# Cross-attention on one core: loads and stores cut into halves that alternate, with x and out laid chunk by chunk

## The chip, the cores and the metric

The kernel runs on one core of a Trainium2 chip. The metric is the device time of the whole program in microseconds; lower is better.

## The reference

Per batch: scores against the context, a softmax over the context rows, the weighted sum of the context rows, and x added. There are 64 batches; x is 512 x 512 and the context 77 x 512 in each, all in float32.

```
x:        (64, 512, 512)      ctx_1024: (64, 77, 512)
scores  = einsum('brd,bfd->brf', x, ctx)
weights = softmax(scores, axis=-1)
out     = x + einsum('brf,bfd->brd', weights, ctx)
```

## The kernel before

The host turns x so that d lies on the 128 partitions. A batch is one tile of 128 partitions: 2048 values of x (4 row tiles t, 4 chunks c of d, 128 rows r, in the order t c r) and 308 of the context, padded to 2368 values, so 9472 B a partition. One transfer of 1184 KB loads a batch into one of ten slots `xc_sb` (UNROLL = 10); batch 0 is loaded in five pieces (L159, L162) so that work can start early. The result is added into x in its slot and stored from there, 8192 B a partition, in one transfer of 1024 KB (L177). Only the last two batches are stored chunk by chunk (L168).

Each engine runs a software pipeline over the batches, written out by hand with semaphores. In step t of each engine:

- TensorE (L300): transposes the context of batch t-1 (L273), computes the scores of batch t (L263, 64 matmuls), transposes the probabilities of t-1 (L283), and multiplies for batch t-2 (L296, 8 matmuls). Before the scores it waits for the batch's load, `x_loaded` (L254).
- ScalarE: the exponentials of t (L349), copies out of PSUM for t-1 and t (L319).
- VectorE: the maximum of t (L402), low parts (L382), the reciprocal (L410), and the four adds of batch t-2, one for each chunk of d (L377), each of which raises `chunk_added`.
- GpSimd: the probabilities of t (L220) and the context columns of t+1 (L205, L206); it waits for the load of t+1 first (L227).
- SyncE (L170) issues every transfer, all on one queue: the store of batch t-2, once `chunk_added` says that all its four chunks are done (L176), and then the load of batch t+5 (AHEAD = 5) into the slot that batch t-5 had, once `stored` says that the store of t-5 has landed (L181). The first ten loads are issued ahead of all steps.

So load b lets the scores of b run; the same step's adds finish batch b-2, whose store frees the slot for load b+8.

Of the kernel before, what the change touches and what calls it, by code (L numbers as in the profile page):

```python
# [35 lines left out]
F32 = mybir.dt.float32  # L36
# [5 lines left out]
P = 128  # L42
UNROLL = 10
Q = 32
H = 64
AHEAD = UNROLL - 5
DMA = 16
WARM = 12
KEYS = 77
LINE = 64  # L50


# [10 lines left out]


def cross_attention(nc, xcT, outT):
    B, _, T, C, _ = outT.shape
    K, W = KEYS, xcT.shape[2]
    R = T * P
    Z = K - Q
    assert 2 * Q < K < 3 * Q and K + Z <= P and R == C * P  # L70
    assert UNROLL % 2 == 0 and 2 < AHEAD and C * R * 4 <= 4 * 2048

# [5 lines left out]
    with ExitStack() as stack:  # L78
        def sbuf(name, shape, dtype=F32):
            return stack.enter_context(nc.sbuf_tensor(name, shape, dtype))  # L80

        def psum(name, shape):
            return stack.enter_context(nc.psum_tensor(name, shape, F32))

        def semaphore(name):
            return stack.enter_context(nc.semaphore(name))


        xc_sb = [sbuf(f"xc_sb{s}", [P, W]) for s in range(UNROLL)]
        x_sb = [slot[:, 0:T * R].rearrange("p (t c r) -> p t c r", t=T, c=C) for slot in xc_sb]  # L90
        ctxT_sb = [slot[:, T * R:T * R + C * K].rearrange("p (c k) -> p c k", c=C) for slot in xc_sb]
        identity = sbuf("identity", [P, P])
        ones = sbuf("ones", [P, 512], F32R)
# [7 lines left out]

        pT = [[sbuf(f"pT{s}_{n}", [P, R], F32R) for n in range(2)] for s in range(2)]
        ctx = [[sbuf(f"ctx{s}_{n}", [P, C * P], F32R) for n in range(2)] for s in range(2)]

        scores = [psum(f"scores{s}", [P, 512]) for s in range(2)]
        pT_ps = psum("pT_ps", [P, 512])
        ctx_ps = psum("ctx_ps", [P, 512])
        context = [psum(f"context{c}", [P, R]) for c in range(C)]

        x_loaded = [semaphore(f"x_loaded{s}") for s in range(UNROLL)]  # L110
        first_ctx_loaded = semaphore("first_ctx_loaded")
        first_loaded = [None] + [semaphore(f"first_loaded{t}") for t in range(1, T)]
        stored = [semaphore(f"stored{s}") for s in range(UNROLL)]
# [20 lines left out]
        context_ready = semaphore("context_ready")  # L134
        chunk_added = semaphore("chunk_added")

        def tiles(bank):
            return bank[:, 0:T * K].rearrange("p (t k) -> p t k", t=T)

        def steps(engine, step, end, peel=PEEL, rounds=ROUNDS):  # L140

            for t in range(peel):
                step(0, t)
            with engine.Fori(0, rounds) as i:
                for u in range(UNROLL):
                    step(i, peel + u)
            for t in range(peel + rounds * UNROLL, end):
                step(0, t)
# [2 lines left out]

        @block.sync
        def _(sp):
            def load(b):
                if b.offset > 0:
                    sp.dma_start(xc_sb[b.slot][:], xcT[b.index]).then_inc(x_loaded[b.slot], DMA)
                    return

                sp.dma_start(xc_sb[0][:, T * R:W], xcT[0, :, T * R:W]).then_inc(first_ctx_loaded, DMA)  # L159
                for t in range(T):  # L160
                    rows = slice(t * R, t * R + R)
                    sp.dma_start(xc_sb[0][:, rows], xcT[0, :, rows]).then_inc(first_loaded[t] if t else x_loaded[0], DMA)  # L162

            def store_by_chunk(b):

                for c in range(C):
                    sp.wait_ge(chunk_added, b.index * C + c + 1)
                    sp.dma_start(outT[b.index, :, :, c], x_sb[b.slot][:, :, c]).then_inc(stored[b.slot], DMA)  # L168

            def step(i, t):  # L170
                if t >= B:
                    store_by_chunk(Batch(i, t - 2))
                elif t >= 2:
                    b = Batch(i, t - 2)

                    sp.wait_ge(chunk_added, b.index * C + C)  # L176
                    sp.dma_start(outT[b.index], x_sb[b.slot][:]).then_inc(stored[b.slot], DMA)  # L177
                if UNROLL <= t + AHEAD < B:
                    b = Batch(i, t + AHEAD)

                    sp.wait_ge(stored[b.slot], b.round * DMA)  # L181
                    load(b)

            for t in range(UNROLL):
                load(Batch(0, t))

            steps(sp, step, peel=PEEL + UNROLL, rounds=ROUNDS - 2, end=B + 2)

            for s in range(UNROLL):
                by_chunk = s in ((B - 2) % UNROLL, (B - 1) % UNROLL)  # L190
                stores = len(range(s, B, UNROLL)) + (C - 1 if by_chunk else 0)
                sp.wait_ge(stored[s], stores * DMA)

        @block.gpsimd
        def _(pool):
            nc.gpsimd.memset(identity[:], 0.0).then_inc(identity_zeroed, 1)

            pool.wait_ge(identity_zeroed, 1)
            nc.gpsimd.affine_select(out=identity[:], in_=identity[:], compare_op=ALU.not_equal, fill=1.0,
                                    base=0, pattern=[[-1, P]], channel_multiplier=1).then_inc(identity_ready, 1)  # L200

            def arrange_ctx(b):

                cols, source = ctx_cols[b.parity], ctxT_sb[b.slot]
                nc.gpsimd.tensor_copy(cols[:, :, 0:K], source[:])  # L205
                nc.gpsimd.tensor_copy(cols[:, :, K:K + Z], source[:, :, Q:K]).then_inc(ctx_cols_ready, 1)  # L206

            def wait_for_sums(b):
                if b.offset >= 2:

                    pool.wait_ge(probs_turned, b.index - 1)

                pool.wait_ge(inv_sum_ready, b.index + 1)

            def normalise(b):

                scale = inv_sum[b.parity][:].unsqueeze(2)
                for cols, keys in ((slice(0, K), slice(0, K)), (slice(K, K + Z), slice(Q, K))):
                    source = exps[b.parity][:, :, keys]
                    last = nc.gpsimd.tensor_tensor(probs[b.parity][:, :, cols], source,  # L220
                                                   scale.to_broadcast(list(source.shape)), ALU.mult)
                last.then_inc(probs_ready, 1)

            def step(i, t):

                b = Batch(i, t + 1)
                pool.wait_ge(x_loaded[b.slot], b.round * DMA + DMA)  # L227
                if t >= 1:
                    pool.wait_ge(ctx_turned, b.index - 1)
                wait_for_sums(Batch(i, t))  # L230
                normalise(Batch(i, t))
                arrange_ctx(b)

            pool.wait_ge(first_ctx_loaded, DMA)
            arrange_ctx(Batch(0, 0))
            steps(pool, step, end=B - 1)
            wait_for_sums(Batch(0, B - 1))
            normalise(Batch(0, B - 1))

        @block.tensor  # L240
        def _(pe):
# [9 lines left out]
            def score(b):  # L251
                if b.offset == 0:
                    pe.wait_ge(first_ctx_loaded, DMA)
                pe.wait_ge(x_loaded[b.slot], b.round * DMA + DMA)  # L254
                if b.offset >= 2:

                    pe.wait_ge(exps_ready, b.index - 1)
                for t in range(T):
                    if b.offset == 0 and t > 0:
                        pe.wait_ge(first_loaded[t], DMA)  # L260
                    for c in range(C):
                        for h in (slice(0, H), slice(H, P)):
                            last = nc.tensor.matmul(tiles(scores[b.parity])[h, t, :], x_sb[b.slot][:, t, c, h],  # L263
                                                    ctxT_sb[b.slot][:, c, :], start=(c == 0), stop=(c == C - 1))
                last.then_inc(scores_ready, 1)

# [99 lines left out]
        def _(dve):  # L366

            nc.vector.memset(ones[:].bitcast(F32), 1.0).then_inc(ones_ready, 1)  # L368
            for s in range(2):
                for tile in (probs[s][:, :, K + Z:P], ctx_cols[s][:, :, K + Z:P], ctx[s][1][2 * Q:3 * Q, :].bitcast(F32)):  # L370
                    nc.vector.memset(tile, 0.0).then_inc(pads_zeroed, 1)

            def add(b, c):

                dve.wait_ge(context_ready, b.index * C + c + 1)
                x = x_sb[b.slot][:, :, c, :]
                nc.vector.tensor_tensor(x, context[c][:].rearrange("p (t r) -> p t r", t=T), x,  # L377
                                        ALU.add).then_inc(chunk_added, 1)

# [51 lines left out]
            for c in range(2):  # L431
                add(Batch(0, B - 2), c)
# [34 lines left out]
```

## Time and profile before

| | us |
|---|---|
| median of 3 runs | 364.63 (364.18 to 364.69) |
| the profiled execution's own time | 364.36 |
| its span, first to last instruction | 362.6 |
| TensorE, matmuls busy | 339.7 (94%) |
| VectorE busy | 277.4 (77%) |
| ScalarE busy | 268.1 (74%) |
| GpSimd busy | 116.9 (32%) |
| TensorE's granted clock, mean | 0.993 of full speed |

The page cuts the span into 40 slices of some 9 us. A digit is an engine's busy share in tenths; the row DMA is the mean busy share of the 16 DMA engines, and GB/s what they moved together. A transfer counts as landed when the last of its engines has finished its part. The chain of waits is followed back from the end: at each step to what released it.

### The profile page before, as it was taken

The page shows a single profiled execution, that of the slowest core. Times are in us where ns is not written, and L with a number is a line of the kernel's source. Part 1 is how long each engine was busy: PE and PEld are TensorE (multiplying, and loading weights), DVE is VectorE, ACT ScalarE, POOL GpSimd, SP SyncE. Part 2 cuts the span into 40 slices and gives each one's busy share as a digit, 9 for nine tenths or more (in the row PEclk, how much of TensorE's full clock was granted, in tenths as well). Part 3 has the DMA queues.
Part 4 walks back from the last instruction along what each step waited for, and adds up shares of the span by engine and source line. Part 5 has one row for each costly group of instructions (what it writes and reads, how often), then busy time and mean ns, then how long its engine had stood idle before and what let it go on. Part 6 is the DMA issues. An engine that isn't in the chain of part 4 may idle for free.

```text
span 362.6 us, 13706 instructions
## 1 busy us (share of the span) xinstructions
PE 339.7 (94%) x5132; PEld 294.1 (81%) x5132; DVE 277.4 (77%) x519; ACT 268.1 (74%) x833; POOL 116.9 (32%) x262
## 2 busy tenths in 40 slices
PE   8799999999999999999999999999999999999972
PEld 6688888888888888888888887787877878778751
DVE  1388888888888888888888877778778787787873
ACT  1687788778777877787778777768677686776860
POOL 1332343244324432432344234242332432424320
PEclk9999999999999999999999999999999999999997
DMA  7999999999999999999999999999999999997367
GB/s 262 422 424 418 419 413 423 424 425 426 426 432 424 426 425 431 423 426 429 428 428 425 429 425 428 424 428 425 425 425 420 408 412 395 404 402 326 153 249 231
DMA packets 22959, 144.91 MB, mean 400 GB/s; under 512 B 2208, under 2 KB 6432, under 8 KB 6944
## 3 DMA queue, kind: packets, MB, share of 16 engines
q1 hardware_dynamic: 22944, 144.71, 96.6%
q8 instruction: 9, 0.15, 0.2%
q14 instruction: 6, 0.05, 0.0%
HBM read 77.59 MB, written 67.11 MB: 399 GB/s over the span
## 4 chain that ended last, share of the span: by engine, by line
PE 57%; DMA 34%; ACT 3%; DVE 2%; issue 1%; SPq 1%; ACTq 0%; DVEq 0%
PE scores L263 26%; PE context L296 19%; DMA xc_sb<-xcT 18%; DMA outT<-xc_sb 16%; PE pT_ps L283 7%; PE ctx_ps L273 4%; ACT exps L349 2%; DVE xc_sb L377 2%; ACT pT L319 1%; DVE pT L382 1%; SPq L162 0%; ACTq L78 0%; DVEq L78 0%; SPq L159 0%; DVE inv_sum L410 0%
## 5 line engine op out<-in xcount | busy, mean ns | idle before, releaser
L319 ACT ACTIVATE pT<-pT_ps 96x512 fp32r<-96x512 f32 (+2 forms) x192 | 113.5, 591 | 73.8 <-PE pT_ps L283 71.6
L377 DVE TENSOR_TENSOR xc_sb<-context,xc_sb 128x512 f32<-128x512 f32 x256 | 164.6, 685 | 0.1
L263 PE MATMUL scores<-xc_sb 128*64 128x77 f32 x4096 | 152.3, 231 | 10.8 <-DMA xc_sb<-xcT 10.8
L263 PEld LDWEIGHTS scores<-xc_sb 128*64 128x64 f32 x4096 | 142.3, 136 | 23.6 <-DMA xc_sb<-xcT 16.8
L220 POOL TENSOR_TENSOR probs<-exps,inv_sum 128x308 f32<-128x308 f32 (+1 forms) x128 | 73.6, 597 | 230.2 <-DVE inv_sum L410 138.2
L296 PE MATMUL context<-pT,ctx 128*128 128x512 f32 x512 | 134.2, 404 | 0.8 <-issue 0.8
L296 PEld LDWEIGHTS context<-pT,ctx 128*128 128x128 f32 x512 | 91.4, 189 | 17.8 <-issue 1.2
L349 ACT ACTIVATE exps<-scores,neg_max 128x77 f32<-128x77 f32 x256 | 78.3, 317 | 7.5 <-DVE neg_max L402 7.5
L402 DVE TENSOR_REDUCE neg_max<-scores 128x4 f32<-128x308 f32 x64 | 30.6, 479 | 68.4 <-PE scores L263 68.4
L319 ACT ACTIVATE ctx<-ctx_ps 128x512 fp32r<-128x512 f32 (+1 forms) x128 | 75.7, 591 | 2.3
L349 ACT ACTIVATION_READ_ACCUMULATOR exps<-scores,neg_max 128x1 f32 x256 | 51.0, 199 | 0.0
L382 DVE TENSOR_TENSOR pT<-pT_ps,pT 77x512 fp32r<-77x512 f32 x64 | 43.3, 677 | 1.1 <-ACT pT L319 1.0
L382 DVE TENSOR_TENSOR ctx<-ctx_ps,ctx 77x512 fp32r<-77x512 f32 x64 | 43.3, 677 | 0.7 <-ACT ctx L319 0.7
L283 PE MATMUL pT_ps<-identity,probs 128*128 128x128 f32 x256 | 41.9, 286 | 2.0 <-DVE pT L382 2.0
L273 PEld LDWEIGHTS ctx_ps<-identity,ctx_cols 128*128 128x128 f32 x256 | 31.7, 140 | 9.4 <-issue 0.9
L273 PE MATMUL ctx_ps<-identity,ctx_cols 128*128 128x128 f32 x256 | 38.6, 273 | 0.7 <-DVE ctx L382 0.7
L283 PEld LDWEIGHTS pT_ps<-identity,probs 128*128 128x128 f32 x256 | 26.7, 140 | 7.7 <-POOL probs L220 1.9
L205 POOL COPY ctx_cols<-xc_sb 128x308 f32<-128x308 f32 x64 | 28.6, 447 | 1.7 <-DMA xc_sb<-xcT 1.7
L206 POOL COPY ctx_cols<-xc_sb 128x180 f32<-128x180 f32 x64 | 21.8, 341 | 0.0
L410 DVE RECIPROCAL inv_sum<-row_sum 128x4 f32<-128x4 f32 x64 | 11.4, 178 | 7.9 <-ACT exps L349 2.8
L245 PE MATMUL context<-ones 128*128 128x512 f32 x12 | 5.2, 617 | 1.5 <-DVE ones L368 1.5
L245 PEld LDWEIGHTS context<-ones 128*128 128x128 f32 x12 | 3.8, 327 | 2.4 <-DVE ones L368 1.5
(11 smaller groups left out, 3.9 us busy)
## 6 DMA issues: line engine op xcount, KB each, us to landing
xc_sb<-xcT SPq DMA_DIRECT2D x63, 1184.0 KB, 17.7
outT<-xc_sb SPq DMA_DIRECT2D x62, 1024.0 KB, 15.3
outT<-xc_sb SPq DMA_DIRECT2D x8, 256.0 KB, 3.9
xc_sb<-xcT SPq DMA_DIRECT2D x4, 256.0 KB, 3.9
xc_sb<-xcT SPq DMA_DIRECT2D x1, 160.0 KB, 2.3
```

The costliest lines, as they stand in the source:

```text
L205: nc.gpsimd.tensor_copy(cols[:, :, 0:K], source[:])
L206: nc.gpsimd.tensor_copy(cols[:, :, K:K + Z], source[:, :, Q:K]).then_inc(ctx_cols_ready, 1)
L220: last = nc.gpsimd.tensor_tensor(probs[b.parity][:, :, cols], source, scale.to_broadcast(list(source.shape)), ALU.mult)
L263: last = nc.tensor.matmul(tiles(scores[b.parity])[h, t, :], x_sb[b.slot][:, t, c, h], ctxT_sb[b.slot][:, c, :], start=(c == 0), stop=(c == ...
L273: last = nc.tensor.transpose(ctx_ps[:, c * P:(c + 1) * P], ctx_cols[b.parity][:, c, :], identity[:])
L283: last = nc.tensor.transpose(pT_ps[:, t * P:(t + 1) * P], probs[b.parity][:, t, :], identity[:])
L296: last = nc.tensor.matmul(context[c][:], ctx[b.parity][n][:, c * P:(c + 1) * P], pT[b.parity][n][:], start=(n == 0), stop=(n == 1))
L319: return nc.scalar.activation(out, in_, ACT.Copy)
L349: last = nc.scalar.activation(exps[s][:, r, :], tiles(scores[s])[:, r, :], ACT.Exp, bias=neg_max[s][:, r:r + 1], accum_out=row_sum[s][:, r ...
L377: nc.vector.tensor_tensor(x, context[c][:].rearrange("p (t r) -> p t r", t=T), x, ALU.add).then_inc(chunk_added, 1)
L382: return nc.vector.tensor_tensor(out, value, high.bitcast(F32), ALU.subtract)
L402: nc.vector.tensor_reduce(neg_max[b.parity][:], tiles(scores[b.parity]), AX.X, ALU.max, negate=True).then_inc(neg_max_ready, 1)
```

## The change

Batches 1 to 63 of x and of the output lie in the order c t r, so that each chunk of d is one contiguous run of 512 values in a partition, and half a batch (two chunks) one run of 1024. Batch 0 keeps the order t c r. Every load but batch 0's goes out as two transfers: values 0 to 1023 (4096 B a partition), and 1024 to 2367 (5376 B, with the second half of x and the context). Every store but the last two batches' goes out as two of 4096 B a partition. SyncE's step is now: first half of the store of t-2, once two of its chunks are added (for batch 0 once all four are); wait for the slot; first half of load t+5; second half of the store, once all four chunks are added; second half of the load. The waits for a load ask for both halves, and so does the wait for a free slot. The last two batches' chunk stores have one run of 2048 B a partition in place of four of 512 B. The matmuls, the adds and all else compute the same on the new view `x_sb(b)`.

```diff
+        def x_sb(b):
+            x = xc_sb[b.slot][:, 0:T * R]
+            if b.offset == 0:
+                return x.rearrange("p (t c r) -> p t c r", t=T, c=C)
+            return x.rearrange("p (c t r) -> p t c r", t=T, c=C)
...
+        def loaded(b):
+            return b.round * PARTS * DMA + (PARTS if b.slot else 1) * DMA
...
-            def load(b):
-                if b.offset > 0:
-                    sp.dma_start(xc_sb[b.slot][:], xcT[b.index]).then_inc(x_loaded[b.slot], DMA)
-                    return
+            def load(b, n):
+                part = slice(n * HALF, W if n else HALF)
+                sp.dma_start(xc_sb[b.slot][:, part], xcT[b.index, :, part]).then_inc(x_loaded[b.slot], DMA)
...
+            def store(b, n):
+                part = slice(n * HALF, n * HALF + HALF)
+
+                sp.wait_ge(chunk_added, b.index * C + (C if b.offset == 0 else C // PARTS * (n + 1)))
+                sp.dma_start(outT[b.index, :, part], xc_sb[b.slot][:, part]).then_inc(stored[b.slot], DMA)
+
             def store_by_chunk(b):
 
                 for c in range(C):
+                    part = slice(c * R, c * R + R)
                     sp.wait_ge(chunk_added, b.index * C + c + 1)
-                    sp.dma_start(outT[b.index, :, :, c], x_sb[b.slot][:, :, c]).then_inc(stored[b.slot], DMA)
+                    sp.dma_start(outT[b.index, :, part], xc_sb[b.slot][:, part]).then_inc(stored[b.slot], DMA)
 
             def step(i, t):
                 if t >= B:
                     store_by_chunk(Batch(i, t - 2))
-                elif t >= 2:
-                    b = Batch(i, t - 2)
-
-                    sp.wait_ge(chunk_added, b.index * C + C)
-                    sp.dma_start(outT[b.index], x_sb[b.slot][:]).then_inc(stored[b.slot], DMA)
-                if UNROLL <= t + AHEAD < B:
-                    b = Batch(i, t + AHEAD)
-
-                    sp.wait_ge(stored[b.slot], b.round * DMA)
-                    load(b)
+                    return
+                for n in range(PARTS):
+                    if t >= 2:
+                        store(Batch(i, t - 2), n)
+                    if UNROLL <= t + AHEAD < B:
+                        b = Batch(i, t + AHEAD)
+                        if n == 0:
+
+                            sp.wait_ge(stored[b.slot], b.round * PARTS * DMA)
+                        load(b, n)
```

On SyncE, near the end of the program (the last steps that still load, then the stores that are left), the order is this before. `outT<-xc_sb` is a store, `xc_sb<-xcT` a load, and the numbers are partitions x values.

```order
L177 DMA outT<-xc_sb 128x2048 [waits chunk_added]
L156 DMA xc_sb<-xcT 128x2368 [waits stored2]
L177 DMA outT<-xc_sb 128x2048 [waits chunk_added]
L156 DMA xc_sb<-xcT 128x2368 [waits stored3]
L177 DMA outT<-xc_sb 128x2048 [waits chunk_added] x5
L168 DMA outT<-xc_sb 512x1x128 [waits chunk_added] x8
```

The same place after the change:

```order
L181 DMA outT<-xc_sb 128x1024 [waits chunk_added]
L169 DMA xc_sb<-xcT 128x1024 [waits stored2]
L181 DMA outT<-xc_sb 128x1024 [waits chunk_added]
L169 DMA xc_sb<-xcT 128x1344
L181 DMA outT<-xc_sb 128x1024 [waits chunk_added]
L169 DMA xc_sb<-xcT 128x1024 [waits stored3]
L181 DMA outT<-xc_sb 128x1024 [waits chunk_added]
L169 DMA xc_sb<-xcT 128x1344
L181 DMA outT<-xc_sb 128x1024 [waits chunk_added] x10
L188 DMA outT<-xc_sb 128x512 [waits chunk_added] x8
```

Each whole store and each whole load has become two; the second half of the store now stands behind the wait for the slot and the first half of the load, and the five whole stores ahead of the chunk stores are ten halves.

## Rows read from the trace of the kernel before

**Rows 1.** The page: span, busy time by engine, DMA share and rate by slice
```profile
span 362.6 us, 13706 instructions
...
PE 339.7 (94%) x5132; PEld 294.1 (81%) x5132; DVE 277.4 (77%) x519; ACT 268.1 (74%) x833; POOL 116.9 (32%) x262
...
PE   8799999999999999999999999999999999999972
...
DMA  7999999999999999999999999999999999997367
GB/s 262 422 424 418 419 413 423 424 425 426 426 432 424 426 425 431 423 426 429 428 428 425 429 425 428 424 428 425 425 425 420 408 412 395 404 402 326 153 249 231
```

**Rows 2.** The chain that ended last: start us, length us, what
```profile
3.08 8.04 DMA xc_sb<-xcT
...
187.14 2.31 PE scores L263 x64
...
192.33 2.31 PE scores L263 x64
...
207.91 2.31 PE scores L263 x64
...
213.39 0.69 DVE xc_sb L377
214.24 18.80 DMA outT<-xc_sb
233.21 19.62 DMA xc_sb<-xcT
252.88 2.38 PE scores L263 x64
...
323.44 19.70 DMA xc_sb<-xcT
343.18 2.38 PE scores L263 x64
...
356.30 0.60 DVE xc_sb L377
```

**Rows 3.** Windows: length, busy by engine, PEclk, DMA share, GB/s
```profile
220.00:280.00 60.00, 56.07 (x852) 48.49 (x849) 45.25 (x85) 43.73 (x139) 19.01 (x43) 1.00 1.01 425
...
335.00:340.00 5.00, 4.62 (x77) 3.96 (x76) 3.70 (x8) 4.11 (x13) 1.81 (x4) 1.00 0.42 174
...
358.00:360.00 2.00, 0.00 (x0) 0.00 (x0) 0.00 (x0) 0.00 (x0) 0.00 (x0) 0.50 1.00 290
```

**Rows 4.** Waits: who waited for whom: us in total, times, longest us
```profile
SPq L156 <- DMA outT<-xc_sb: 35.8, 22, 1.9
...
PE scores L263 <- DMA xc_sb<-xcT: 10.8, 25, 1.6
```

**Rows 5.** The page: packets, and issues with KB each and us to landing
```profile
DMA packets 22959, 144.91 MB, mean 400 GB/s; under 512 B 2208, under 2 KB 6432, under 8 KB 6944
...
xc_sb<-xcT SPq DMA_DIRECT2D x63, 1184.0 KB, 17.7
outT<-xc_sb SPq DMA_DIRECT2D x62, 1024.0 KB, 15.3
...
xc_sb<-xcT SPq DMA_DIRECT2D x1, 160.0 KB, 2.3
```

**Rows 6.** DMA, 240 to 280 us: queue, packets, MB, share of 16 engines
```profile
q1 hardware_dynamic: 2162, 16.99, 101.1%
```

**Rows 7.** SyncE's timeline late in the kernel: start us, us, what it issued
```profile
259.28 0.34 SPq L177 DMA_DIRECT2D outT<-xc_sb  x1
261.49 0.35 SPq L156 DMA_DIRECT2D xc_sb<-xcT  x1
...
326.93 22.81 SPq L177 DMA_DIRECT2D outT<-xc_sb  x5
```

More of the change, by code:

```diff
@@ L49 @@
 KEYS = 77
+TILES = 4
+CHUNKS = 4
+PARTS = 2
 LINE = 64
@@ L65, in cross_attention @@
 def cross_attention(nc, xcT, outT):
-    B, _, T, C, _ = outT.shape
-    K, W = KEYS, xcT.shape[2]
+    B, _, W = xcT.shape
+    K, T, C = KEYS, TILES, CHUNKS
     R = T * P
+    HALF = T * R // 2
     Z = K - Q
@@ L89, in cross_attention @@
         xc_sb = [sbuf(f"xc_sb{s}", [P, W]) for s in range(UNROLL)]
-        x_sb = [slot[:, 0:T * R].rearrange("p (t c r) -> p t c r", t=T, c=C) for slot in xc_sb]
+        def x_sb(b):
[3 more added lines that the diff above has]
+            return x.rearrange("p (c t r) -> p t c r", t=T, c=C)
         ctxT_sb = [slot[:, T * R:T * R + C * K].rearrange("p (c k) -> p c k", c=C) for slot in xc_sb]
@@ L153, in _, with load_first @@
         def _(sp):
-            def load(b):
-                if b.offset > 0:
-                    sp.dma_start(xc_sb[b.slot][:], xcT[b.index]).then_inc(x_loaded[b.slot], DMA)
-                    return
+            def load(b, n):
+                part = slice(n * HALF, W if n else HALF)
+                sp.dma_start(xc_sb[b.slot][:, part], xcT[b.index, :, part]).then_inc(x_loaded[b.slot], DMA)
+            def load_first():
                 sp.dma_start(xc_sb[0][:, T * R:W], xcT[0, :, T * R:W]).then_inc(first_ctx_loaded, DMA)
@@ L172, in step @@
                     store_by_chunk(Batch(i, t - 2))
-                elif t >= 2:
-                    b = Batch(i, t - 2)
-                    sp.wait_ge(chunk_added, b.index * C + C)
-                    sp.dma_start(outT[b.index], x_sb[b.slot][:]).then_inc(stored[b.slot], DMA)
-                if UNROLL <= t + AHEAD < B:
-                    b = Batch(i, t + AHEAD)
-                    sp.wait_ge(stored[b.slot], b.round * DMA)
-                    load(b)
-            for t in range(UNROLL):
-                load(Batch(0, t))
+                    return
[7 more added lines that the diff above has]
+                        load(b, n)
+            load_first()
+            for t in range(1, UNROLL):
+                for n in range(PARTS):
+                    load(Batch(0, t), n)
             steps(sp, step, peel=PEEL + UNROLL, rounds=ROUNDS - 2, end=B + 2)
@@ L190, in _ @@
                 by_chunk = s in ((B - 2) % UNROLL, (B - 1) % UNROLL)
-                stores = len(range(s, B, UNROLL)) + (C - 1 if by_chunk else 0)
+                stores = len(range(s, B, UNROLL)) * PARTS + (C - PARTS if by_chunk else 0)
                 sp.wait_ge(stored[s], stores * DMA)
@@ L226, in step @@
                 b = Batch(i, t + 1)
-                pool.wait_ge(x_loaded[b.slot], b.round * DMA + DMA)
+                pool.wait_ge(x_loaded[b.slot], loaded(b))
                 if t >= 1:
@@ L253, in score @@
                     pe.wait_ge(first_ctx_loaded, DMA)
-                pe.wait_ge(x_loaded[b.slot], b.round * DMA + DMA)
+                pe.wait_ge(x_loaded[b.slot], loaded(b))
                 if b.offset >= 2:
@@ L262, in score @@
                         for h in (slice(0, H), slice(H, P)):
-                            last = nc.tensor.matmul(tiles(scores[b.parity])[h, t, :], x_sb[b.slot][:, t, c, h],
+                            last = nc.tensor.matmul(tiles(scores[b.parity])[h, t, :], x_sb(b)[:, t, c, h],
                                                     ctxT_sb[b.slot][:, c, :], start=(c == 0), stop=(c == C - 1))
@@ L375, in add @@
                 dve.wait_ge(context_ready, b.index * C + c + 1)
-                x = x_sb[b.slot][:, :, c, :]
+                x = x_sb(b)[:, :, c, :]
                 nc.vector.tensor_tensor(x, context[c][:].rearrange("p (t r) -> p t r", t=T), x,
@@ L448 @@
     T = R // P
-    xT = np.asarray(x).reshape(B, T, P, C, P).transpose(0, 4, 1, 3, 2).reshape(B, P, R * C)
+    x5 = np.asarray(x).reshape(B, T, P, C, P)
+    xT = x5.transpose(0, 4, 3, 1, 2).reshape(B, P, R * C).copy()
+    xT[0] = x5[0].transpose(3, 0, 2, 1).reshape(P, R * C)
     ctxT = np.asarray(ctx_1024).reshape(B, K, C, P).transpose(0, 3, 2, 1).reshape(B, P, C * K)
-    assert K == KEYS
+    assert K == KEYS and T == TILES and C == CHUNKS
     W = -(-(R * C + C * K) // LINE) * LINE
@@ L461 @@
     xcT_dram = nc.dram_tensor("xcT", xcT.shape, F32, kind="ExternalInput").ap()
-    outT_dram = nc.dram_tensor("outT", (B, P, T, C, P), F32, kind="ExternalOutput").ap()
+    outT_dram = nc.dram_tensor("outT", (B, P, R * C), F32, kind="ExternalOutput").ap()
     cross_attention(nc, xcT_dram, outT_dram)
@@ L465 @@
     outT = result.results[0]["outT"]
-    return np.ascontiguousarray(outT.transpose(0, 2, 4, 3, 1)).reshape(B, R, D)
+    out = outT.reshape(B, P, C, T, P).transpose(0, 3, 4, 2, 1).reshape(B, R, D).copy()
+    out[0] = outT[0].reshape(P, T, C, P).transpose(1, 3, 2, 0).reshape(R, D)
+    return out
```

## The prediction

> **What bounds the kernel now.** I read the page's slices first, then the chain of waits, then the DMA figures by window. The slices show TensorE and the DMA engines both at 9 tenths or more almost throughout [rows 1], so shares alone do not name the bound. The chain does. Up to about 210 us it runs on TensorE alone: one batch's scores start at 187.14, the next at 192.33, 5.19 us apart [rows 2] (the last so paced, batch 39's, start at 207.91). From 214.24 on it is a loop of transfers: a store takes 18.80 us from issue to landing, the load that waits for its slot 19.62 us, then the scores start, and about 6.4 us later (252.88 to 259.28 [rows 2, 7]) the next store of the loop is issued. One turn lasts 45.1 us (the loads of the loop are issued at 233.21 and 323.44, two turns apart) [rows 2]. By the code, load b lets score b run, that step frees store b-2, and the slot of b-2 takes load b+8, so a turn is eight batches and a batch takes 5.64 us there. TensorE waits for loads 25 times, and SyncE waits 22 times for a store to free a slot [rows 4].
>
> Why 5.64? One batch moves 1184 + 1024 KB [rows 5], which is 2.261 MB, and between 220 and 280 us the queue moved 425 GB/s at share 1.01 [rows 3]: 5.32 us. The other 0.32 us shows in the tail. Load 63 is issued at 323.44 and lands at 343.14 [rows 2], yet between 335 and 340 us the 16 engines together are busy for only 0.42 of the time, at 174 GB/s [rows 3]. So most of them have nothing left while the load is still outstanding: **one or a few of the engines straggle**. A transfer has landed only when its slowest engine is done, so the straggler paces the loop with 5.64 us a batch, and it is never without work: it has more than three batches queued (19 us to landing against 5.64). In the first 210 us it builds up the lag behind the slack of the ten loads issued ahead.
>
> So what counts is the total work of the straggler's queue from the first load to the last store; when a transfer is issued counts only in the tail.
>
> **The change, part by part.** *More transfers.* 63 loads become 126 (512 and 672 KB), 62 whole stores become 124 (512 KB). The bytes stay. A transfer of 128 rows gives each engine 8 packets and one small packet for the semaphore: 138 transfers, 138 x 16 = 2208 packets under 512 B, as the page counts, and a row of 9472 or 8192 B is one packet [rows 5]. So each added transfer adds 9 packets to each engine.
>
> What is a packet worth beside its bytes? No row shows 4 KB packets, so I bound it. In the last chunk stores the packets are 512 B: 290 GB/s at share 1.00 [rows 3] is 0.904 us for 256 KB, that is 33 packets and 16,384 B an engine. In the bulk 5.320 us hold 18 packets and 141,312 B an engine. Two equations in cost a and rate r: 8.625 x 0.904 - 5.320 = 2.477 = 266.6 a, so a = 9.3 ns and r = 27.4 B/ns. This is the upper end. For the lower: the fastest slice of the page moved 432 GB/s [rows 1]; if that were the rate with no cost per packet, 141,312 B would take 5.234 us and the other 0.087 us, over 18 packets, are 4.8 ns. The records of the bulk overlap (101.1% of the engines' time [rows 6]), 3 ns a packet, which speaks for less than 9.3. I take 6.5 ns: 58 ns per added transfer (ends 43 and 84).
>
> Ahead of the landing of load 63 stand 63 added load halves and 57 added store halves (batches 0 to 56). 120 x 0.058 = **+7.0 us** (5.2 to 10.1), all on the path, because the straggler is never idle.
>
> *The straggler itself.* Its surplus was 0.32 us a batch. I take it as tied to the bytes, which stay the same: 0. The bounds come with the rivals.
>
> The Trainium skill, page "DMA: Bandwidth & Descriptors", section "Why small descriptors are slow (HBM only)", speaks against this change too, but more mildly: a fixed overhead of about 3 cycles a packet. With the 850 MHz of its section on where 436 GB/s comes from, that is an estimate of 3.5 ns, below my lower end; the term would be 120 x 9 x 3.5 ns = 3.8 us. The rows of this trace give 4.8 at least, so I stay with the rows.
>
> *Stores that start after two of four adds, and a load between them.* A half is issued about 1.4 us earlier, two adds of 0.69 [rows 2]. It joins 19 us of queued work, so it lands no sooner: 0. SyncE issues two more transfers a step, at about 0.35 us each, in a step of 5.64: covered, with 4 us to spare. The wait for a free slot (35.8 us in all, 1.9 at most [rows 4]) now has the second store half queued behind it. In the row pairs the load goes out 2.2 us after its store (issued at 259.28 and 261.49 [rows 7]), so that half is issued up to some 2 us later than now, again into a full queue: 0. If the queue were not full, each would cost up to 2 us a batch. TensorE and GpSimd still wait for both halves, so the first half's early landing gives nothing. The slot wait asks for both halves too.
>
> *Layout.* The adds read and write one run of 512 instead of four of 128; VectorE is busy 77% [rows 1] and not on the path before the tail: 0, and at most 0.2 us over the last adds, either way.
>
> *The tail.* The last two batches' chunk stores become 2 KB packets, 8 an engine and not 32: 24 x 6.5 ns = 0.16 us less each, 8 of them, 1.3 us, or by 9.3 ns 1.8 us. They start only after the straggler has worked off the stores of batches 57 to 61, issued from 326.93 on [rows 7]; those have five added halves: +0.3. Last add to the end is 362.6 - 356.9 = 5.7 us now [rows 1, 2], and a 160 KB transfer on an empty queue landed in 2.3 [rows 5], so up to 3 us could go if no engine lagged. I take -1.0 in all for the tail with the five halves in it (ends -2.5 and +0.5).
>
> **Sum**, against the profiled execution: 364.36 + 7.0 - 1.0 = **370.4 us**. The median, 364.63, stands 0.27 above it; I leave that, and say 370.5.
>
> **Rivals.**
> 1. *Alternation relieves the straggler* (faster). If its surplus comes from long runs of one direction, runs of half the length could cut it. Whole lag now: 63 loads and 57 stores are 136.2 MB, 320 us at 425 GB/s. Load 1 lands at 11.1 [rows 2] and is 2.9 us of that, so the stretch begins at about 8; the average engine would land load 63 near 328, the straggler does at 343: 15 us. Halved, that gives back 7.5: 370.4 - 7.5 = 362.9. It decides from 7 us on, where the packets' price is paid. Wholly gone, load 63 comes at 335 against 343, 8 less, and 2 less in the tail: 354.4. TensorE would allow it: score 40 starts at 213.1, and 23 more at 5.19 are 332.5. For it: the surplus exists and its cause is not in these rows. Against: it persists for 100 us at a steady cadence, and bytes do not change. Chance 0.17.
> 2. *The straggler's surplus goes with packets or transfers.* Then it doubles: 0.32 x 57 = 18 more, 389. Chance 0.10.
> 3. *No effect.* The packets' price vanishes in overlap on the straggler as well (0 to 2 us, less the tail's 1): 364.4. Chance 0.06.
>
> **Numbers.** Forecast 0.67, its own range 366 to 377 (ends of the packet price, the tail, and 3 us for the straggler's surplus). A measurement of this kernel can tell about 0.2% (0.7 us) from no change. Faster: 0.16, nearly all of rival 1; same 0.05, most of rival 3; slower 0.79. The range leaves out rival 2, the better half of rival 1 and the far ends: 362 to 378.
>
> **What would show it.** About 38,000 packets against 22,959, the same megabytes; GB/s in the middle slices down from 425 to about 417; SyncE's cadence in the late loop 5.64 + 2 x 0.058 = 5.75; loads waited for from before 213 us and load 63 landing near 350; the engines' share again low for some 15 us ahead of that. Wrong if the cadence stays or falls under 5.6 (rival 1), or passes 5.9 (rival 2), or if the DMA share drops in the middle, which would mean that the queue runs dry and SyncE's order matters after all.

## The result, and the profile after

The changed kernel takes 366.4 us in the median (365.9 to 366.77, 5 runs) against 364.63: the ratio is 1.0056, interval 1.0045 to 1.0066, so it is slower by 1.8 us between the medians and 2.0 by the ratio. The profiled execution took 365.9 us with a span of 364.1, against 364.36 and 362.6. The prediction was 370.5, slower by 5.9; the sign is right and the size wrong by a factor of about three.

The page of the changed kernel, the lines that answer to [rows 1] and [rows 5]:

```profile
span 364.1 us, 14043 instructions
...
PE 340.2 (93%) x5132; PEld 294.0 (81%) x5132; DVE 277.3 (76%) x519; ACT 268.1 (74%) x833; POOL 116.9 (32%) x262
...
GB/s 255 417 411 413 417 416 416 418 418 418 421 420 419 421 418 420 421 420 419 421 420 420 420 421 418 411 413 415 419 417 408 395 399 401 412 412 402 271 221 230
DMA packets 37888, 144.93 MB, mean 398 GB/s; under 512 B 4208, under 2 KB 4336, under 8 KB 37872
...
outT<-xc_sb SPq DMA_DIRECT2D x124, 512.0 KB, 11.0
xc_sb<-xcT SPq DMA_DIRECT2D x63, 672.0 KB, 16.6
xc_sb<-xcT SPq DMA_DIRECT2D x63, 512.0 KB, 8.9
```

The packets are 37,888 where about 38,000 were forecast, with the same megabytes. In the middle slices, 11 to 24, the rate is 418 to 421 GB/s, where 423 to 432 stood and 417 was expected. From slice 25 on it is lower, 411 to 419 and then some 400. The chain of the changed kernel, in order of time (start us, length us, what):

```profile
216.02 15.99 DMA outT<-xc_sb
...
232.79 15.98 DMA outT<-xc_sb
...
249.54 15.96 DMA outT<-xc_sb
...
266.27 15.96 DMA outT<-xc_sb
...
284.04 16.56 DMA xc_sb<-xcT
...
328.46 16.67 DMA xc_sb<-xcT
345.18 2.38 PE scores L285 x64
...
358.28 0.60 DVE xc_sb L399
```

From 216 to 282 us the loop is a new one: a store half lands, which ends SyncE's wait for the slot, and the store half behind that wait is issued. The store halves repeat every 16.75 us, three batches, so 5.58 us a batch, where [rows 2] gave 5.64. I had expected 5.75. The scores of batch 63 start at 345.18 and not at 343.18: 2.0 us later, where 7.0 were forecast. From the start of those scores to the end of the span are 18.9 us against 19.4: 0.5 us less, where 1.0 was forecast.

SyncE's waits, and its issues of stores by line (duration in ns: min/median/max), of the changed kernel:

```profile
SPq L181 <- DVE xc_sb L399: 89.2, 58, 3.8
SPq L169 <- DMA outT<-xc_sb: 34.8, 38, 2.0
```
```profile
L181 SPq DMA_DIRECT2D outT<-xc_sb x124: 332/528/3451, 21.6 to 351.4; - x124
```

The same line for the kernel before:

```profile
L177 SPq DMA_DIRECT2D outT<-xc_sb x62: 332/338/354, 21.9 to 349.4; - x62
```

Issuing a store takes up to 3.45 us now. The prediction had each issue at about 0.35 us. More transfers are outstanding at the start of an issue between 220 and 280 us (8 in the median, where before has 6), which may be why; no run here tests it.

**How the lag is read below.** The trace has a landing record for each of the 16 DMA engines in each transfer. For load b I take the last of them (when the load counts as landed) and the one of the median engine (of its last part); the difference is the lag of the slowest engine. "Late" is the last engine's time per batch between the landings of loads 40 and 60. "Second" is the last landing but one. These are worked out from the records, in us; load 63 is the last load:

```
kernel              load 63: last  second  median   lag    late us a batch
before                  343.1   331.6    328.5   14.6      5.65
changed                 345.1   342.2    334.6   10.6      5.58
whole                   342.7   331.4    328.2   14.5      5.65
pairs                   351.7   350.1    340.5   11.2      5.77
pairs_wait_first        349.7   348.1    339.0   10.7      5.74
loads_halved            346.8   345.1    333.6   13.2      5.70
stores_halved           359.3   358.2    355.5    3.9      5.88
store_load_store        359.1   359.0    355.4    3.7      5.89
quarters                356.8   354.4    350.5    6.3      5.74
reads_only              331.5   331.4    330.1    1.4      5.35
copy_whole              327.2   327.0    325.1    2.0      5.28
copy_alt                331.8   331.3    330.8    1.0      5.40
copy_pairs              333.4   332.5    331.2    2.2      5.40
copy_pe                 334.1   326.5    325.0    9.1      5.43
copy_dve                329.3   326.9    324.8    4.5      5.31
copy_act                327.5   326.8    325.2    2.3      5.28
copy_pool               327.5   327.1    325.1    2.4      5.31
copy_alt_pe             340.7   337.8    330.8    9.9      5.55
copy_pairs_pe           341.2   339.5    331.2    9.9      5.57
```

The row for before confirms what the prediction inferred: one engine lands its share 14.6 us after the median one, and no other is more than 3.1 us behind it. In the row of the changed kernel the median engine is 6.1 us later and the last one 2.0: the added packets cost every engine, but the slowest lost 4 us of its lag. A second engine, which was 3.1 us behind the median, is 7.6 behind it now. The records do not name the engines. The question is where the 4 us came from.

Load 40 dates it. It lands at 213.2 us before (median engine 204.9) and at 216.9 in the changed kernel (208.3). Ahead of it stand 74 added halves, 40 of loads and 34 of stores, which at the price found below, 0.044 us each, makes 3.3 us. The slowest engine is 3.7 us later for them, the median one 3.4. So up to here the slowest engine got no relief. It came after load 40: from there to load 63 the slowest engine took 128.2 us where before took 129.9, though 46 halves were added.

### The profile page after: what moved, and what is told of

It is laid out like the page before. It is cut to its first block, busy times and chain, and to the rows that moved or that the text cites. A ratio compares the mean times of both kernels' runs of the same rounds, so it can differ in the third digit from the quotient of the medians.

```text
span 364.1 us, 14043 instructions
## 1 busy us (share of the span) xinstructions
PE 340.2 (93%) x5132; PEld 294.0 (81%) x5132; DVE 277.3 (76%) x519; ACT 268.1 (74%) x833; POOL 116.9 (32%) x262
## 2 busy tenths in 40 slices
DMA packets 37888, 144.93 MB, mean 398 GB/s; under 512 B 4208, under 2 KB 4336, under 8 KB 37872
## 4 chain that ended last, share of the span: by engine, by line
DMA 60%; PE 29%; SPq 3%; DVE 3%; issue 2%; ACT 2%; DVEq 0%; ACTq 0%
DMA outT<-xc_sb 44%; DMA xc_sb<-xcT 16%; PE scores L285 14%; PE context L318 9%; PE pT_ps L305 4%; PE ctx_ps L295 2%; DVE xc_sb L399 2%; SPq L169 1%; ACT exps L371 1%; SPq L181 1%; ACT pT L341 1%; DVE pT L404 1%; SPq L175 0%; DVE ctx L404 0%; ACTq L82 0%
```

## The experiments

Theory A: alternation relieves the one slow engine, and the added transfers cost a little less than I took. Theory B: the packets are cheap and alternation does nothing. The first four kernels tell them apart.

**The layout alone.**

```diff
-PARTS = 2
+STORE_PARTS = 1
+LOAD_PARTS = 1
```

> The new layout and the contiguous chunk stores of the last two batches alone; loads and stores whole, as before. Theory A (alternation relieves the one slow DMA engine, and the added transfers cost about 0.032 us each): no relief and no price, only the tail, 0.5 to 1.5 us below before, about 363.6; late cadence 5.64 us a batch as before. Theory B (the packets are cheap and alternation does nothing; the slow engine's surplus goes with the length of a packet): the same here. A rival on the layout: if the order c t r itself cost something in the adds or the matmuls, it would come out at 364.6 or above.

Measured 363.67 us, ratio to before 0.9983 (0.9974 to 0.9992): the layout gains 0.6 us, most of it in the tail (load 63 lands 0.4 us earlier, and the span is 1.1 us shorter). The late cadence is that of before. It is the only version here that beats both kernels, by 0.17% and 0.7%.

**Halves in pairs.** The order on SyncE becomes store, store, wait, load, load.

```diff
-                for n in range(PARTS):
-                    if t >= 2:
-                        store(Batch(i, t - 2), n)
+                if t >= 2:
+                    for n in range(STORE_PARTS):
+                        store(Batch(i, t - 2), n)
...
+                    for n in range(LOAD_PARTS):
+                        load(b, n)
```

> The changed kernel with one edit: both halves of the store, then the wait, then both halves of the load; no alternation, the same packets. Theory A: the price of 120 added transfers stays and the relief goes, so some 2 us above the changed kernel, about 368.3, late cadence near 5.70. Theory B: no different from the changed kernel within 0.3 us, 366.4, cadence 5.58. Theory C (the second store half is held back by the slot wait and that costs time): 1 us or more below the changed kernel.

Measured 371.76 us, ratio 1.0202 (1.0189 to 1.0215). Same packets, same bytes, another order: 5.4 us above the changed kernel, more than twice what theory A said, and 7.5 above before. Theories B and C are out. The 370.5 forecast would have been near for this kernel, but by luck, as the next rows show. Windows of the pairs, then of the changed kernel (columns as in [rows 3]):

```profile
140.00:180.00 40.00, 37.63 (x588) 32.65 (x588) 31.68 (x59) 30.64 (x94) 13.45 (x30) 1.00 1.02 420
220.00:280.00 60.00, 54.52 (x853) 47.25 (x850) 43.68 (x82) 42.47 (x132) 19.31 (x44) 1.00 1.01 388
```
```profile
140.00:180.00 40.00, 38.80 (x625) 33.94 (x624) 31.81 (x59) 31.19 (x95) 14.43 (x32) 1.00 1.02 420
220.00:280.00 60.00, 56.40 (x862) 48.63 (x861) 46.68 (x87) 45.75 (x143) 19.71 (x44) 1.00 1.02 414
```

Both move 420 GB/s at first. Late in the run the pairs move 388 at share 1.01, so their packets take longer. Between 200 and 260 us those of 5376 B have a mean of 221 ns and 1.6% of them last over 600, against 207 ns and 0.1% in the changed kernel. The table says the same: the median engine lands load 63 5.9 us later than in the changed kernel, and the lag is hardly larger. The slowest engine is 2.3 us later at load 40, with the median engine at the same time within 0.2, and another 4.3 after it, while all are slow. So some 2 us of the difference between the two orders are the slow engine's by itself; the rest comes while packets stall on the others too. Which of the two causes the other there is not shown.

**Whole rows, alternating by partitions.**

```diff
-                sp.dma_start(xc_sb[b.slot][:, part], xcT[b.index, :, part]).then_inc(x_loaded[b.slot], DMA)
+                rows = slice(n * H, n * H + H)
+                sp.dma_start(xc_sb[b.slot][rows, :], xcT[b.index, rows, :]).then_inc(x_loaded[b.slot], DMA)
```

> Alternation with whole packets: a half is 64 of the 128 partitions with whole rows of 8192 or 9472 B, not half of each row. Only the semaphore packets are added. Theory A: relief without the price, near 1.5 to 2 us below the whole-transfer kernel, about 362; late cadence near 5.52. Theory B: like the whole-transfer kernel, within 0.5 us of it, cadence 5.64. If 64 partitions are served unevenly by the engines it is far slower than either.

This told nothing of alternation. The first four slices of its page, 11.5 us each, when only loads run, show why:

```profile
GB/s 225 231 224 226 275 375 356 415 421 418 421 425 417 368 374 357 322 313 302 300 303 302 305 302 303 302 303 301 302 300 299 304 299 303 302 302 307 250 217 266
```

Loads of 64 partitions run at 224 to 231 GB/s, about half of [rows 1]'s 422. The page is that of one execution, of 460.7 us; the seven spread from 386 to 461, and the three shortest have a ratio of 1.068 (1.062 to 1.074).

**Quarters.** `STORE_PARTS = LOAD_PARTS = 4`, alternating.

> Each load and store in four parts that alternate (packets of 2048 B, the last load part 3328 B). 360 more transfers ahead of the last landing than before, at 0.032 us each 11.5 us. Theory A: relief at least that of halves, so 364 + 11.5 - 3 = 372, DMA rate 409 GB/s in the middle. With my predicted price of 0.058 us a transfer it would be 382. Theory B: 374 to 376.

Measured 378.34, ratio 1.0388 (1.0374 to 1.0401): 6 us above theory A's number and below the 382 of my price. The last load came 13.7 us later than before for 360 more transfers, 38 ns each net. The lag stays near 5 to 6 us from load 25 on.

**Which half of the transfers, and which order.** The next three change `STORE_PARTS` and `LOAD_PARTS` apart, with one order more; the fourth takes the stores away.

> Stores in two halves, one right after the other, loads whole. 57 added transfers at the 0.045 us that the middle of the run without waits showed (5.28 to 5.37 us a batch with two added). Theory A (only alternation relieves the slow engine): whole-transfer kernel 363.7 + 2.6 = 366.3. Rival (shorter store transfers relieve it by themselves, in whatever order): 364.5 or less. Rival (the slow engine's surplus goes with the number of store packets): 368 or more.

Measured 381.1, ratio 1.0455 (1.044 to 1.0469): two of the three expectations failed, and the third (368 or more) has the number but not the reason, a slow engine's surplus. Here no single engine is to blame, the lag is 3.9 and the median engine lands load 63 27 us later than before. The rate is low throughout, as the window shows (columns as in [rows 3]):

```profile
220.00:280.00 60.00, 53.68 (x816) 46.36 (x813) 43.82 (x82) 41.88 (x131) 18.16 (x40) 1.00 0.99 387
```

387 GB/s at share 0.99: the packets themselves take longer. By the packet records, those of 9472 B have a mean of 400 ns between 200 and 260 us, with a median of 356, where before has a mean of 356; 8% of them last over 600 ns. Why whole loads stall beside halved stores, and not beside whole ones, stays open.

> Loads in two halves, one right after the other, stores whole. 63 added transfers at 0.045 us: 2.8. Theory A: 363.7 + 2.8 = 366.5. Rival (the surplus goes with store packets): the same here, and then the kernel with both in pairs (371.8) owes its other 5 us to the stores. Neither: 368 or more would put that on the loads.

Measured 367.49, ratio 1.0081 (1.0068 to 1.0095), 1 us above what theory A gave; the late cadence rose by 0.05 for one added transfer a batch. Two engines lag here, by 13.2 and 11.5 us.

The third has the order

```diff
+                    store(Batch(i, t - 2), 0)
...
+                    load(b, 0)
+                if t >= 2:
+                    store(Batch(i, t - 2), 1)
```

> The kernel with halved stores, in the order first store half, whole load, second store half. Theory A: the relief of alternation (5 us between the kernels in pairs and alternating) comes at least in half, so 2 to 4 us below the kernel with halved stores, 362.5 to 364.3, which would be at or under both kernels. Without theory A: as the kernel with halved stores, within 0.3 us.

Measured 380.95, ratio 1.0435 (1.0409 to 1.046): no different from the halved stores, the expectation of theory A failed. Since the stall of the loads bounds both, this says little of the slow engine, but it shows that alternation is no cure by itself.

```diff
-                sp.dma_start(outT[b.index, :, part], xc_sb[b.slot][:, part]).then_inc(stored[b.slot], DMA)
+                sp.dma_start(scratch[b.slot % 5][:], xcT[b.index, :, part]).then_inc(stored[b.slot], DMA)
```

> Leaves out the stores of batches 0 to 61: in the place of each goes a load of 1024 KB of the same batch's x into a spare tile of SBUF, so the queue carries the same bytes and packets and all are reads of HBM. Theory A, with the surplus in the stores: no engine straggles, the average and the last engine keep together, loads are early enough for TensorE, late steps at 5.3 us a batch or less, near 355 us. Rival (one engine is slow at whatever it does): 364 as before, late cadence 5.64.

Measured 354.08 us in one run. The lag is 1.4 us: beside the computation, **the slow engine is slow at stores only**. Its windows (columns as in [rows 3]) show no thinning ahead of load 63, which lands at 331.5 us, where [rows 3] has 0.42:

```profile
220.00:280.00 60.00, 60.00 (x912) 52.33 (x907) 49.57 (x92) 47.78 (x153) 19.98 (x44) 1.00 1.01 423
...
325.00:330.00 5.00, 5.00 (x81) 4.34 (x80) 4.12 (x9) 4.17 (x13) 1.81 (x4) 1.00 1.00 419
```

The packet records of before agree. Between 200 and 260 us its store packets of 8192 B have a mean of 311.4 ns and its load packets of 9472 B one of 356.3, where the copy without computation below has 309.0 and 356.0. Were the 2.4 ns of the stores all on one of the 16 engines, with its 8 packets, that is 2.4 x 16 x 8 = 0.31 us a batch, the surplus of the prediction.

**The transfers without the computation.** Theory E: the engine is slow at stores by itself. Theory D: what the compute engines do slows it. All blocks but SyncE's are taken out, and a store waits for a load in place of the adds:

```diff
-                sp.wait_ge(chunk_added, b.index * C + (C if b.offset == 0 else C // STORE_PARTS * (n + 1)))
...
+                if t >= 2:
+                    now = Batch(i, t)
+                    sp.wait_ge(x_loaded[now.slot], loaded(now))
```

> Leaves out all computation: SyncE alone, the transfers of the whole-transfer kernel in the same order on the same queue, each store waiting for the load of two batches later in place of the adds; x itself is stored. Theory E (the slow engine is slow at stores by itself): the last engine falls behind the average as with the computation, 15 us by the end of the loads, 5.65 us a batch late, about 355 to 360 us in all. Theory D (it is slowed by what the compute engines do in SBUF at the same time): no lag beyond the 1.5 us of the reads-only kernel, 5.3 us a batch, near 345 us.

> As the copy with whole transfers, computation left out, with the alternating halves of the changed kernel. Theory E with relief by alternation: late cadence 5.58, 2 to 3 us above the copy with whole transfers. Theory D: 5.37 to 5.40 a batch, no lag, 5 us above the copy with whole transfers.

> As the copy with alternating halves, computation left out, in the order store, store, load, load. Theory E with relief by alternation: late cadence 5.77, 5 us above the alternating copy. If it is no different from the alternating copy, what alternation saves has to do with the compute engines, or with when SyncE issues.

Measured 347.02, 352.02 and 353.13 us. Windows of the first two (here the columns after the length are GpSimd's busy time, clock, DMA share, GB/s):

```profile
220.00:280.00 60.00, 0.00 (x0) 1.00 1.01 428
```
```profile
220.00:280.00 60.00, 0.00 (x0) 1.00 1.02 421
```

The lag is 2.0, 1.0 and 2.2 us, against 14.6 in before and 10.6 and 11.2 in the kernels with these orders: **theory D**. The engine is slowed only with the computation beside it. And this is the clean price of the added transfers: 5.0 us in the time; by the rates, 2.261 MB at 428 and 421 GB/s are 5.28 and 5.37 us, so 0.044 us per added transfer, 4.9 ns a packet, and 120 of them are 5.3 us. Between the two orders there is 1.1 us here, not 5.4.

**The wait moved.** To see whether it is the moment of issue that helps, the pairs once more, with the wait for the slot ahead of both stores.

```diff
+                    sp.wait_ge(stored[b.slot], b.round * STORE_PARTS * DMA)
+                if t >= 2:
+                    for n in range(STORE_PARTS):
+                        store(Batch(i, t - 2), n)
```

> The kernel with halves in pairs, with the wait for a free slot moved ahead of both stores. The order in the queue is that of the pairs (371.8 us), the moment of issue is later for both stores, as it is for one of them in the changed kernel. If the order in the queue is what counts: 371.8 within 0.5. If it was the later issue of a store that helped the changed kernel: 369 or less. If waiting ahead of the stores costs time: 373 or more.

Measured 370.79, ratio 1.0185 (1.0159 to 1.0211), between two of the expectations. Moved in this way, the moment of issue is worth 1 us at most; the other 4.4 go with the order in the queue. (The kernel does not copy the changed kernel's moments of issue, so it does not settle them.)

**One compute engine at a time**, on constant tiles beside `copy_whole`. TensorE's block, for example:

```diff
+            with pe.Fori(0, 64) as i:
+                for t in range(T):
+                    for c in range(C):
+                        for h in (slice(0, H), slice(H, P)):
+                            nc.tensor.matmul(tiles(scores[0])[h, t, :], x[:, t, c, h], keys[:, c, :],
+                                             start=(c == 0), stop=(c == C - 1))
...
+                for c in range(C):
+                    nc.tensor.matmul(context[c][:], konst[:, 0:P], konst[:, 0:R], start=True, stop=True)
```

> Computation left out: the copy with whole transfers, and beside it TensorE alone running as many matmuls of the sizes of the scores, transposes and products, 64 times over, on a constant tile. If the slowing of one DMA engine's stores comes with TensorE (its reads of SBUF, or what its instructions cause): the last engine falls 10 us or more behind the average, late cadence above 5.5. If not: lag 2.0 us and 5.28 as in the copy.

> Computation left out: the copy with whole transfers, and beside it VectorE alone, 480 adds of PSUM and SBUF into SBUF of 128x512. If the slowing comes with VectorE's reads and writes: a growing lag, 5.5 a batch late. If not: 2.0 us and 5.28.

> Computation left out: the copy with whole transfers, and beside it ScalarE alone, 540 copies from PSUM to SBUF of 128x512. If the slowing comes with ScalarE's writes: a growing lag, 5.5 a batch late. If not: 2.0 us and 5.28.

> Computation left out: the copy with whole transfers, and beside it GpSimd alone, 700 copies of 128x308 in SBUF, some three times as dense as in the kernel. If the slowing comes with GpSimd: a growing lag, 5.5 a batch or more late. If not: 2.0 us and 5.28.

Times of one run each, in the order TensorE, VectorE, ScalarE, GpSimd: 446.18 (TensorE's own work), 349.07, 347.31 and 347.3 us. The lags are 9.1 us with TensorE, 4.5 with VectorE, 2.3 and 2.4 with the others, against 2.0. The expected 5.5 a batch came nowhere (5.43 and 5.31 at most), so neither alone gives the whole lag. TensorE's work is not quite the kernel's: its products here take 592 ns each where the kernel's take 404, so a round lasts 6.9 us. In the window of `copy_pe` the engines together still move what they moved in `copy_whole`, while near the landing of load 63, at 334.1 us, they thin out, if less than in [rows 3]:

```profile
220.00:280.00 60.00, 60.00 (x684) 39.49 (x678) 0.00 (x0) 0.00 (x0) 1.00 1.01 428
330.00:335.00 5.00, 5.00 (x32) 2.72 (x29) 0.00 (x0) 0.00 (x0) 1.00 0.91 382
```

**The two orders beside TensorE alone.** The same block beside `copy_alt` and `copy_pairs`.

> Computation left out: the copy with alternating halves, and beside it TensorE alone on a constant tile, as in the copy with TensorE (446 us is TensorE's own time; what counts is when load 63 lands). Beside TensorE the whole-transfer copy took 5.43 us a batch against 5.28, and load 63 landed at 334.1 against 327.2. If alternation relieves the slow engine beside TensorE alone: surplus 0.10 or less over the 5.37 of the alternating copy, load 63 at 336 or earlier. If not: 5.52 a batch, 338.5 or later.

> The same with halves in pairs. If alternation is what relieves: 1.5 us or more later than the alternating one with TensorE, load 63 at 338.5 or later. If both land within 0.5 us of each other, the 5 us between the two kernels need more of the computation than TensorE.

Load 63 lands at 340.7 and 341.2, 0.5 us apart, both with a lag of 9.9. TensorE is a source of the slowing, but beside it alone the order does not matter, and halves bring no relief: the lag was 9.1 with whole transfers, and a second engine now lags by 7.0 and 8.3 us, where it was 1.5. Late in both runs nothing stalls as it does in the pairs: the median engine takes 5.37 us a batch, as without TensorE. So what the order is worth beside the whole computation, the stalls above all, needs more than TensorE, and its cause stays open; VectorE, ScalarE and GpSimd were tried in only one of the orders, and combinations in none.

## Why the prediction was wrong, point by point

- **The bound** of the kernel before was right: a loop of transfers paced by one engine that lags. The inference from share 0.42 [rows 3] holds in the landing records (14.6 us; I had worked out 15). In the changed kernel the loop is another, of store halves, and two engines lag within 3 us of each other.
- **The price of the added transfers** was too high. I took 58 ns from between 43 and 84; the copies show 44, which makes 5.3 us in place of 7.0. This is inside the stated 5.2 to 10.1. In the Trainium skill, page "DMA: Bandwidth & Descriptors", section "Why small descriptors are slow (HBM only)", about 3 cycles a packet gave an estimate of 3.5 ns and 3.8 us; the 4.9 ns measured lie between that and my 6.5.
- **The step that failed** is "The straggler itself: I take it as tied to the bytes, which stay the same: 0". The slowest engine lost about 3.3 us (2.0 measured at load 63, less 5.3; the copies' own load 63 comes 4.6 us later on the last engine and 5.7 on the median one, which would make it 2.6 to 3.7). All of this came after load 40, where its time went from 5.65 to 5.58 us a batch though two transfers were added. Nor is the surplus tied to the bytes: the same bytes give a lag of 1.4 us when all are reads and of 2.0 without the computation. Why it fell in the alternating kernel stays open.
- **Rival 1**, relief by alternation, is in part what happened, with 3.3 us where it said 7.5; it did not outweigh the packets. The pairs, with the same packets, have none of it: their last engine is 8.6 us later than before, more than the price. But most of that is not the slow engine's own: the median engine is 12.0 us later. Shorter runs of one direction as the reason is not shown, since beside TensorE alone they gave nothing.
- **The tail** gave 0.5 of the 1.0 us forecast. The layout alone is worth 0.6.
- Together: 1.7 us too much for the transfers, 3.3 not foreseen on the slow engine and 0.5 too much gain in the tail make 370.4 into 365.9, the profiled execution's time.
- **SyncE's issues** are not 0.35 us but up to 3.45. Whether this cost time no run tells; the prediction's argument, that the slowest engine has work queued all the while, is neither confirmed nor refuted.
- The late cadence "stays or falls under 5.6" was named as the sign of rival 1, and 5.58 was read. The test was the right one. Its own range, 366 to 377, did hold 3 us for the surplus, and the result lies at its low end; the forecast itself took 0 for a quantity whose cause was, as the prediction said, not in the rows.

On the slow engine the Trainium skill has a line, page "DMA: Bandwidth & Descriptors", section "Latency and other measured facts": two of the 16 engines are usually slower in traces, with a guess, called uncertain there, that it comes from the descriptor rings of transfers that GpSimd issues, and for such transfers only. These traces agree that single engines lag, one before the change and two after it. But in [rows 6] the transfers go through the hardware_dynamic queue, and the lag was gone without the computation (2.0 us) and beside GpSimd alone (2.4), so here the slowness has another source.

## What to carry to other kernels

Where all DMA engines look busy but a late load still stands out while their share falls, one engine lags and sets the pace: judge a change by that engine, and look at the median one too, which tells a slow engine from packets that stall everywhere. Measure with the computation taken out, which here separated the price of a packet (5 ns) from what the compute engines do to the queue. A lag whose cause is not known is not a constant to carry through a sum: its ends belong in the range, as here, and a chance of partial relief among the rivals. And halving transfers in a full queue has a price on every engine and a side effect that depends on the mix: the same halves took 366.4 us alternating and 371.8 in pairs, and halving the stores alone 381.1, while the layout without halves was the fastest at 363.7.

## What I had not expected of the hardware

- One DMA engine is slowed beside TensorE (lag 9.1 us over 63 loads) and beside VectorE (4.5), hardly beside ScalarE or GpSimd (2.3, 2.4, against 2.0 alone), each in one run. With all transfers as loads beside the whole computation the lag was 1.4.
- With halved loads beside computation a second engine lags almost as far: 7.6 us in the changed kernel, 11.5 with only the loads halved, 3.1 with whole transfers.
- SyncE's issue of a store took 0.53 us in the median and 3.45 at most with halves, 0.34 and 0.35 with whole transfers.
- Packets of 9472 B went from a mean of 356 to 400 ns when only the stores were halved, 387 GB/s in place of 425 between 220 and 280 us; with both halved it was 414 alternating and 388 in pairs.
- Loads of 64 partitions moved 224 to 231 GB/s where those of 128 moved 422.
